# A four-layer graph network: sums per basis with batched one-hots, block copies and final squares on ScalarE

**Trace summary.** One profiled execution on the slowest core, in us unless ns is written; L12 is line 12 of the kernel. 1 busy time (PEld: TensorE's weight loads), 2 busy tenths in 40 slices (PEclk: granted clock), 3 DMA queues, 4 the chain that ended last, 5 costly groups with the idle time before them and its releaser, 6 DMA issues.

```text
span 3354.2 us, 70172 instructions
## 1 busy us (share of the span) xinstructions
PE 2472.6 (74%) x11593; PEld 1786.4 (53%) x11641; DVE 2066.2 (62%) x7308; ACT 1552.4 (46%) x4317; POOL 2302.1 (69%) x2379
## 2 busy tenths in 40 slices
PE   0899999999999997766666666665766666666666
PEld 0666666666666444555555555553544445444443
DVE  7777777777777335666666656564455555555556
ACT  1666666566566215666666666661222222222221
POOL 4677777777777006777777777774777777777771
PEclk9999999999999995666677777775676766766676
DMA  3456655665677862212112121211211122221111
GB/s 124 87 109 110 109 112 110 109 111 108 124 140 141 238 209 56 54 52 53 53 52 53 53 53 52 53 53 47 53 52 52 52 52 52 52 52 52 52 53 29
DMA packets 278996, 271.09 MB, mean 81 GB/s; under 512 B 203798, under 2 KB 220704, under 8 KB 278816
## 3 DMA queue, kind: packets, MB, share of 16 engines
q0 software_dynamic: 75264, 154.29, 21.2%
q1 hardware_dynamic: 203680, 116.24, 14.2%
HBM read 203.75 MB, written 66.61 MB: 81 GB/s over the span
## 4 chain that ended last, share of the span: by engine, by line
PE 33%; POOL 19%; issue 18%; DMA 11%; DVE 9%; ACT 4%; ACTq 3%; DVEq 2%; SPq 0%; POOLq 0%; PEldq 0%
POOL work L543 19%; PE bank L981 11%; DMA work<-node_table,stage 10%; PE bank L957 10%; PE bank L1022 4%; PE bank L1162 4%; DVE agg L1429 3%; ACT agg L671 2%; PE bank L1018 1%; ACTq L660 1%; PE bank L986 1%; PE bank L964 1%; PE bank L1086 1%; ACT stage L696 1%; DMA adjacency_weights<-agg 1%
## 5 line engine op out<-in xcount | busy, mean ns | idle before, releaser
L543 POOL DMA_INDIRECT work<-node_table,stage x2352 | 2291.2, 974 | 979.9 <-issue 829.2
L957 PE MATMUL bank<-work 128*128 128x140 f32 (+1 forms) x4704 | 1152.5, 366 | 677.2 <-DMA work<-node_table,stage 333.6
L957 PEld LDWEIGHTS bank<-work 128*128 128x128 f32 x4704 | 838.2, 237 | 935.6 <-DMA work<-node_table,stage 328.6
L981 PE MATMUL bank<-agg 128*128 128x350 f32 (+1 forms) x2352 | 815.2, 459 | 0.0
L671 ACT ACTIVATE agg<-iota,agg 128x128 f32<-128x128 f32 x1580 | 540.3, 390 | 222.9 <-issue 182.5
L1376 DVE TENSOR_TENSOR agg<-agg,bank 128x140 f32 (+1 forms) x1176 | 338.9, 288 | 492.4 <-PE bank L957 442.8
L1344 DVE TENSOR_SCALAR work<-iota,key 128x140 f32<-128x140 f32 x1580 | 410.2, 301 | 307.8 <-issue 225.9
L689 ACT ACTIVATE agg<-bank 128x350 f32 x784 | 371.1, 473 | 478.3 <-PE bank L986 235.9
L981 PEld LDWEIGHTS bank<-agg 128*128 128x128 f32 (+1 forms) x2352 | 366.2, 169 | 118.0 <-issue 5.1
L681 ACT ACTIVATE agg<-agg,cols 128x256 f32<-128x256 f32 (+1 forms) x790 | 401.6, 508 | 29.5
L1360 DVE TENSOR_SCALAR agg<-iota,agg,weight 128x350 f32<-128x350 f32 x790 | 341.4, 473 | 81.5 <-PE bank L986 80.1
(11 more groups left out here) (167 smaller groups left out, 1501.2 us busy)
## 6 DMA issues: line engine op xcount, KB each, us to landing
adjacency_weights<-agg SPq DMA_DIRECT2D x245, 240.0 KB
agg<-adjacency_weights SPq DMA_DIRECT2D x30, 1280.0 KB, 6.6
work<-node_table,stage POOLq DMA_INDIRECT x2352
agg<-in_logits SPq DMA_DIRECT2D x1, 3920.0 KB, 15.1
node_table<-work SPq DMA_DIRECT2D x48, 64.0 KB
out<-x SPq DMA_DIRECT2D x6, 256.0 KB
node_table<-hb SPq DMA_DIRECT2D x4, 320.0 KB
agg<-adjacency_weights SPq DMA_DIRECT2D x5, 132.5 KB, 2.7
```

Of the source, the lines that this page charges most:

```text
L543: return pool.indirect_dma_start(dst, None, table, bass.IndirectOffsetOnAxis(ap=index, axis=0))
L957: last = pe.matmul(ps[:, 0:n], msg[:, s, :], oh[:, s % (OHRING * GT), 0:n], start=(j == 0), stop=(j == GT - 1))
L981: last = pe.matmul(pa, lo, a, start=(j == 0), stop=(j == GT - 1 and carry is None))
```

**Starting point.**

- time, median of 3: 3352.47 us (3348.93 to 3355.3)
- profiled execution, its own time: 3356.0 us
- profiled execution, span: 3354.2 us
- TensorE, matmul, busy: 2472.6 us (74%)
- GpSimd busy: 2302.1 us (69%)
- VectorE busy: 2066.2 us (62%)
- ScalarE busy: 1552.4 us (46%)
- mean granted TensorE clock: 0.796

**Task.**

```python
def _L0_gnn_ref(x, edge_norm, bases, w_comp, edge_src, edge_dst, edge_type):
    W = jnp.einsum('rb,bio->rio', w_comp, bases)        # 8 relations from 4 bases
    msg = x[edge_src] * edge_norm[:, None]
    seg = edge_type * N + edge_dst
    agg = jax.ops.segment_sum(msg, seg, num_segments=R * N).reshape(R, N, -1)
    return jnp.einsum('rni,rio->no', agg, W)
def _L1_gnn_ref(...):      # weighted mean of neighbours, one matrix
    return x + alpha * (agg / deg @ W.T + b)
def _rgcn_layer(...):      # L2: two of these, a rectifier between; 10 relations
    mean = (sums / jnp.maximum(cnt, 1.0)[:, None]).reshape(N, NUM_REL, -1)
    return jnp.einsum('nrd,rdo->no', mean, w_rel) + x @ root + bias
def _L3_gnn_ref(...):      # mean of neighbours, then rows of unit length
    out = mean @ W_rel.T + b_rel + x[:res_size] @ W_root.T
    return out / jnp.maximum(jnp.linalg.norm(out, axis=-1, keepdims=True), 1e-12)

h = jnp.maximum(_layernorm(x, axis=-1), 0.0)
x = x + _L0_gnn_ref(h, edge_weight, L0_gnn_bases, L0_gnn_w_comp, src, dst, edge_type_8)
# and the same for L1, L2, L3
```

**Change tried.** In pass 0 the ring holds sums per basis (4) instead of per relation (8), and one slice more for the counts. The one-hot of a tile is 4 x 14 columns; its value is the edge's weight times the coefficient of its relation for the basis. VectorE builds it for eight tiles (four groups) at a time in five operations: compare the relation, multiply by the coefficients, reduce over relations, multiply by the weight, multiply by the window's one-hot. The products of a block take the four bases as they are, so the mixing of eight matrices falls away in this path. In passes 0 and 2 ScalarE takes over the copy of a block's sums and the zeroing of its slot, as it does in pass 3 before. For the last norm ScalarE squares and sums each block, in place of VectorE.

```diff
-TAKEN_BY_ACT = [3]
+TAKEN_BY_ACT = [0, 2, 3]
+SUMS = {0: NBASES, 2: R2, 3: R2}
...
 def take(engine, k, b):
-            n, q = RELS[k] + (k in COUNTS), GATHER[k] * NB
+            n, q = SUMS[k] + (k in COUNTS), GATHER[k] * NB
...
 def pe_group(pe, k, g, u, ring_no, parity, carry):
-            gi, n = GATHER[k], RELS[k] * WIN
+            gi, n = GATHER[k], SUMS[k] * WIN
-            pe.wait_ge(oh_ready, g + (gi * (NG + LAG) + 1))
+            pe.wait_ge(oh_ready, g + (oh_before[k] + 1))
-                last = pe.matmul(ps[:, 0:n], msg[:, s, :], oh[:, s % (OHRING * GT), 0:n],
-                                 start=(j == 0), stop=(j == GT - 1))
+                hot = (oh_b[:, u // HALF, s % (HALF * GT), :] if k == 0 else
+                       oh[:, s % (OHRING * GT), 0:n])
+                last = pe.matmul(ps[:, 0:n], msg[:, s, :], hot, start=(j == 0), stop=(j == GT - 1))
...
 def pe_products(pe, k, b, offset=0):
-                for r in range(R0):
-                    pe.matmul(bank[5][0:m, 0:F], S[:, r, 0:m], wts[:, r, :], start=(r == 0), stop=(r == R0 - 1))
+                for r in range(NBASES):
+                    pe.matmul(bank[5][0:m, 0:F], S[:, r, 0:m], basis[:, r, :], start=(r == 0),
+                              stop=(r == NBASES - 1))
...
 def dve_build(dve, k, g, slot):
+                dve.tensor_tensor(t8_oh[:, :, :], iota[:, 0:R0].unsqueeze(1).broadcast_to([P, tiles, R0]),
+                                  key[:, bass.ds(GT * g, tiles)].unsqueeze(2).broadcast_to([P, tiles, R0]),
+                                  ALU.is_equal).then_inc(coef_step, 1)
...
+                dve.wait_ge(coef_step, g + 1)
+                coef_on(dve.tensor_tensor(picked[:, :, :, :],
+                                          t8_oh[:, :, :].unsqueeze(2).broadcast_to([P, tiles, NBASES, R0]),
+                                          comp[:, :].rearrange("p (r c) -> p c r", c=NBASES).unsqueeze(1).broadcast_to(
+                                              [P, tiles, NBASES, R0]), ALU.mult), 2)
+                coef_on(dve.tensor_reduce(coef[:, :, :], picked[:, :, :, :], X, ALU.add), 3)
+                coef_on(dve.tensor_tensor(coef[:, :, :], coef[:, :, :],
+                                          weight[:, bass.ds(GT * g, tiles)].unsqueeze(2).broadcast_to(
+                                              [P, tiles, NBASES]), ALU.mult), 4)
+                dve.tensor_tensor(oh_b[:, h, :, :].rearrange("p s (c n) -> p s c n", n=WIN),
+                                  n_oh[:, h, :, :].unsqueeze(2).broadcast_to([P, tiles, NBASES, WIN]),
+                                  coef[:, :, :].unsqueeze(3).broadcast_to([P, tiles, NBASES, WIN]),
+                                  ALU.mult).then_inc(oh_ready, HALF)
...
-                if WEIGHTED[k]:
-                    last = dve.tensor_scalar(o, iota[:, 0:n], key[:, c], weight[:, c], ALU.is_equal, ALU.mult)
...
 def dve_gather_pass(dve, k):
-                if k == 0 and r == 0:
-                    dve_mix(dve)
...
 def dve_last(dve):
-                        link(dve.scalar_tensor_tensor(y, bank[Y_BANKS[b % len(Y_BANKS)]][0:m, 0:F],
-                                                      invdeg[0:m, b:b + 1], y, ALU.mult, ALU.add))
-                        dve.tensor_tensor_reduce(out=dist[0:m, 0, :], in0=y, in1=y, scale=1.0, scalar=0.0,
-                                                 op0=ALU.mult, op1=ALU.add,
-                                                 accum_out=rstd[0:m, b:b + 1]).then_inc(y_ready, 1)
+                        dve.scalar_tensor_tensor(y, bank[Y_BANKS[b % len(Y_BANKS)]][0:m, 0:F],
+                                                 invdeg[0:m, b:b + 1], y, ALU.mult, ALU.add).then_inc(y_ready, 1)
...
 def act_pass3(act):
-                act.wait_ge(y_ready, b1)
+                for b in range(b0, b1):
+                    m = rows(b)
+                    act.wait_ge(y_ready, b + 1)
+                    act.activation(ring_w[0:m, b * F:(b + 1) * F], h2[0:m, b, :], ACT.Square,
+                                   accum_out=rstd[0:m, b:b + 1]).then_inc(squared, 1)
+                act.wait_ge(squared, b1)
                 act.activation(rstd[:, b0:b1], rstd[:, b0:b1], ACT.Sqrt).then_inc(norm_ready, 1)
```

More of the change, by code:

```diff
@@ L123, in graph_layers @@
         msg = work[:, NB * F:NB * F + RING * GT * F].rearrange("p (s f) -> p s f", f=F)
-        oh = work[:, NB * F + RING * GT * F:].rearrange("p (s c) -> p s c", c=R2 * WIN)
+        oh_w = work[:, NB * F + RING * GT * F:]
+        oh = oh_w.rearrange("p (s c) -> p s c", c=R2 * WIN)
+        oh_b = oh_w[:, 0:2 * HALF * GT * NBASES * WIN].rearrange("p (h s c) -> p h s c", h=2, c=NBASES * WIN)
         g_msg = work[:, 0:F]
@@ L128, in graph_layers @@
         n_oh = sb("n_oh", [P, 2, HALF * GT, WIN], BF16)
+        t8_oh = sb("t8_oh", [P, HALF * GT, R0], BF16)
+        coef = sb("coef", [P, HALF * GT, NBASES])
         wts = sb("wts", [P, R2, F])
@@ L202, in graph_layers @@
         pieces = carve(PIECES * PIECE * CHUNK).rearrange("p (s b n) -> p s b n", s=PIECES, n=CHUNK)
+        picked = carve(HALF * GT * NBASES * R0).rearrange("p (s c r) -> p s c r", c=NBASES, r=R0)
         col[0] = col_pass
@@ L278, in graph_layers @@
         oh_ready = sem("oh_ready")
+        coef_step = sem("coef_step")
         seg_done = sem("seg_done")
@@ L313, in graph_layers @@
         y_ready = sem("y_ready")
+        squared = sem("squared")
         norm_ready = sem("norm_ready")
@@ L604, in graph_layers @@
         POOL_PREP = 9 + 2 * -(-NB // SLOTS)
+        OH0 = -(-(NG + LAG) // HALF) * HALF
+        oh_before = {0: 0, 2: OH0, 3: OH0 + NG + LAG}
         def take(engine, k, b):
-            n, q = RELS[k] + (k in COUNTS), GATHER[k] * NB
+            n, q = SUMS[k] + (k in COUNTS), GATHER[k] * NB
             slot = ring[:, 0:n, bass.ds(ring_place(b), P)]
@@ L845, in act_pass3 @@
             act_root4(act, NFULL)
+            act.wait_ge(zeroed, len(GATHER) * NB)
             for c in range(NC):
                 b0, b1 = c * SLOTS, min((c + 1) * SLOTS, NB)
-                act.wait_ge(y_ready, b1)
+                for b in range(b0, b1):
[4 more added lines that the diff above has]
+                act.wait_ge(squared, b1)
                 act.activation(rstd[:, b0:b1], rstd[:, b0:b1], ACT.Sqrt).then_inc(norm_ready, 1)
@@ L1016, in pe_products @@
             if k == 0:
-                for r in range(R0):
-                    pe.matmul(bank[5][0:m, 0:F], S[:, r, 0:m], wts[:, r, :], start=(r == 0), stop=(r == R0 - 1))
-                last = pe.transpose(bank[7][0:m, 0:R2], S[0:R2, R0, 0:m], ident[0:R2, 0:R2])
+                for r in range(NBASES):
+                    pe.matmul(bank[5][0:m, 0:F], S[:, r, 0:m], basis[:, r, :], start=(r == 0),
+                              stop=(r == NBASES - 1))
+                last = pe.transpose(bank[7][0:m, 0:R2], S[0:R2, NBASES, 0:m], ident[0:R2, 0:R2])
             elif k in GATHER:
@@ L1327, in dve_build, with coef_on @@
                 tiles = HALF * GT
+                def coef_on(ins, i):
+                    ins.then_inc(coef_step, 1)
+                    dve.wait_ge(coef_step, g + i)
+                dve.tensor_tensor(t8_oh[:, :, :], iota[:, 0:R0].unsqueeze(1).broadcast_to([P, tiles, R0]),
+                                  key[:, bass.ds(GT * g, tiles)].unsqueeze(2).broadcast_to([P, tiles, R0]),
+                                  ALU.is_equal).then_inc(coef_step, 1)
                 dve.wait_ge(seg_done, g + (gi * NG + HALF))
@@ L1335, in dve_build @@
                                   ALU.is_equal)
[L1337 to L1340, removed]
-                if WEIGHTED[k]:
-                    last = dve.tensor_scalar(o, iota[:, 0:n], key[:, c], weight[:, c], ALU.is_equal, ALU.mult)
-                else:
-                    last = dve.tensor_scalar(o, iota[:, 0:n], key[:, c], None, ALU.is_equal)
-            last.then_inc(oh_ready, 1)
+                dve.wait_ge(coef_step, g + 1)
[11 more added lines that the diff above has]
+                                  ALU.mult).then_inc(oh_ready, HALF)
+            if k != 0:
+                dve.wait_ge(seg_done, g + (gi * NG + RING - OHRING + 1))
+                for j in range(GT):
+                    last = dve.tensor_scalar(oh[:, (slot * GT + j) % (OHRING * GT), 0:n], iota[:, 0:n],
+                                             key[:, bass.ds(GT * g + j, 1)], None, ALU.is_equal)
+                last.then_inc(oh_ready, 1)
             if k not in BUILDS:
@@ L1372, in dve_add @@
             ps = bank[u % BANKS]
-            slices = RELS[k] + (k in COUNTS)
+            slices = SUMS[k] + (k in COUNTS)
             win = ring[:, 0:slices, bass.ds(place, WIN)]
@@ L1395, in dve_fold @@
         def dve_fold(dve, k, b):
-            q, n = b + k * NB, RELS[k] + (k in COUNTS)
+            q, n = b + k * NB, SUMS[k] + (k in COUNTS)
             tail = ring[:, 0:n, SLOTS * P:SLOTS * P + WIN]
@@ L1563, in dve_gather_pass @@
             if gi:
```

(6 more changed lines are left out.)

**Effect.** Faster: a run takes 0.64% less time than it did.

The kernel with the change takes 3329.54 us (median of four, 3328.1 to 3335.51), against 3351.84 us for the kernel before in the same comparison. The ratio is 0.9936, with a 95% interval of 0.9919 to 0.9954: 22 us faster, 0.64%.

The account below looks back on a forecast made before the run. Gathers were taken as the bound, with a floor of 1.25 us each. First pass 24 us, middle pass 4 and squares 4 sum to -32 us: 3352 - 32 = 3320 us, range 3282 to 3352.

Parts of the forecast that it names:

- I take 1.25 us as the floor of a gather: Gather passes: a gather takes at least 1.25 us, as in the last pass (780/624), against 1.31 us in the first.
- may give 4 us: Middle pass, 1.28 us a gather: moving its block copies to ScalarE may give 4 us of 22 us to the floor.
- the gathers don't shrink: First pass: gathers keep their length, so neither TensorE's nor VectorE's saving is worth its own size.
- I count half: First pass: reaching the floor would give 784 x 0.06 = 47 us; half is counted, 24 us.
- Neither saving is worth its own size, since the gathers don't shrink: First pass: TensorE's 112 to 56 columns and halved weight products, and VectorE's cheaper one-hot build, gain less than they save.
- I estimate some 1.9 us: First pass, VectorE: five batched operations for four groups take some 1.9 us, about 0.47 us a group for 0.71 us.
- It ends slower if the lighter TensorE load lets the clock fall: First pass: at the lower clock TensorE needs over 2.5 us per group, giving 3400 us; chance of slower 0.10.
- say 4 us: End of kernel: VectorE's squares hold 4.0% of a 154 us chain, 6 us; most goes, say 4 us.

**Why the prediction was right in its total and wrong in its parts.**

The forecast was 3320 us with a range of 3282 to 3352, and the kernel took 3329.54 us. The way and the range were right. The main cause of the measured gain is that ScalarE took the block copies: that line alone, put into the kernel before, gave 3329.95 us, 0.9931 of before, as much as the whole change (0.9936). ScalarE's squares give another 5 to 7 us, and the sums per basis with their batched build take 7.0 us back. That the sum came near is luck in part: the pass that was to give 24 us gave 3.1, and the one that was to give 4 gave 14.8.

1. **"I take 1.25 us as the floor of a gather": it held.** In all three gather passes GpSimd issues one gather after another, nearly always 0.30 us apart, with a median of 0.94 us each. No pass of any run went below 978 us for its 784 gathers, 1.25 us each.

2. **The middle pass "may give 4 us": the right part, sized too small by almost four.** It gave 14.8 us, most of the 22 us that stood above the floor. The forecast named no mechanism for the copies; it only counted that work leaves VectorE, and it held elsewhere that "the gathers don't shrink". They did: the gathers of this pass took 14.9 us less in all. Beside VectorE's two copies of 128x1280 (0.83 us each) a gather takes 1.30 to 1.71 us instead of 0.94, in each of the 24 blocks that are copied while gathers run. With ScalarE making the real copies, two wide copies on VectorE that nothing reads brought the kernel from 3329.95 to 3345.2 us; nine small ones that hold VectorE for the same 1.65 us left it at 3329.28 us. So it is neither VectorE's time nor a wait for the block's sums, but the wide copy itself. ScalarE's copies of the same size (1.25 and 1.27 us) do not do this: pass 3 always had them, and gathers of 946 ns on average.
   The Trainium skill (SBUF — State Buffer, the section on the two separate sides) says that VectorE and GpSimd share a port pair of the memory, that an instruction holds it to its end, and that an fp32 VectorE copy can so starve a GpSimd-issued DMA of its descriptors; a later section of the same page of the Trainium skill, on the bandwidth pool, puts the blocked side's end about 115 ns behind the copy. The traces agree in the timing: the 24 gathers end 0.12 us behind a copy. That it is descriptors which are held up, no row here shows. The Trainium skill's example grows from 620 to about 3100 ns; here the loss is small, since a gather is hit by what is left of the copies: 0.36 to 0.77 us each time, and 14.8 us / 25 blocks = 0.6 us a block over the pass.

3. **"I count half" of the first pass's distance to the floor, 24 us, for fewer TensorE columns and a cheaper build on VectorE: wrong, the pass gave 3.1 us.** This is the step that failed. The half had no rule behind it: it took for granted that less work on VectorE and TensorE means shorter gathers. VectorE's busy time in the first 1000 us did fall by 90 us, but the gathers of the pass took 787.3 us in all, against 785.7 before. Moving the copies to ScalarE, and nothing else, brought this pass down by 10.3 us (gathers 777.7 us in all), and the rest of the change took 7.2 us of that back. Without the four operations that compute the coefficients the changed kernel's pass fell by 12.3 us, to 1034.7; with one-hots built tile by tile, which take more of VectorE's time (518 us of 800 against 507), it fell by 11.1 us. Even so no run gave more than 15.4 us here (1050.1 to 1034.7).
   Part of what the batch adds lies beside its own operations, with gathers of up to 1.5 us. More of it lies at work that both kernels have, the one-hots of 350 columns: gathers that end 0.11 to 0.13 us behind one are 14.1 us longer than usual with the batch, 4.5 us in the kernel before and 1.1 us with only the copies moved. So where VectorE's instructions fall against the gathers counts too; that the batch moves them there is read from the traces and was not tried by itself.

4. **"Neither saving is worth its own size, since the gathers don't shrink" (fewer TensorE columns and products, a cheaper build): the first half held, the reason did not.** TensorE was busy 20 us less in the first 1000 us and the number of gathers in it stayed. With one-hots tile by tile at half the columns, pass 0 was 3.9 us shorter than with only the copies moved and 112 columns. The build's saving turned into a loss. But gathers do shrink, when the right work leaves VectorE.

5. **"I estimate some 1.9 us" for the batch of four groups: right.** It took 220 + 600 + 420 + 205 + 625 ns = 2.07 us.

6. **"It ends slower if the lighter TensorE load lets the clock fall": it fell a little and cost nothing that shows.** The mean granted clock of 100 to 1100 us went from 0.99 to 0.97. With the computing of the coefficients left out it was 0.97 too, from 200 to 1000 us, and pass 0 was 12.3 us shorter; with one-hots tile by tile it was 0.96 and pass 0 was 11.1 us shorter. So the clock was not what held pass 0 up.

7. **The squares, "say 4 us" at the end: right, somewhat low.** Last gather to end went from 72.3 to 66.3 us, and with the squares put back it was 71.9 us and the kernel took 3336.95 us, 7.4 us more. VectorE's turn of four blocks became 1.07 us shorter (4.46 to 3.39 us).

What stays open: what share each of the batched operations has in the longer gathers, and why pass 2, with the same code, took 996.3 us in one trace and 986.1 us in another; the longer one had 64 gathers of over 1.1 us and the other 13. Single times of one kernel lay up to 22 us apart where extra small copies were put into the changed kernel, 13.5 us where the computing of the coefficients was left out, and 1.1 us where only the copies had moved. That this comes from where VectorE's work falls against the gathers was not tried.

**What to carry to other kernels.**

When indirect gathers issued by GpSimd set the pace, look at the duration of the gather instructions and at what VectorE does beside the long ones; VectorE's slack says nothing about that. Move wide copies and fills to ScalarE, even where it takes half as long again. Be slow to batch small VectorE operations into few wide ones there: a smaller busy time of VectorE can come with a longer pass.

**What the runs showed of the hardware.**

- A VectorE copy of 128x1280 fp32 lengthens the gather beside it: beside two of them, 1.64 us, one gather took 1.69 us where 0.94 is usual, and it ended 0.12 us behind them. In pass 2 of the kernel before the same was so in all 24 blocks that were copied while gathers ran. Nine copies of 128x1 over the same 1.65 us left the gather beside them at 0.94 us.
- The wait can fall on VectorE as well: in pass 0 of the kernel before the first copy of a block, 128x1152, took 1.34 to 1.35 us, and in pass 2, with 128x1280, 0.83 us in 20 of 24 blocks. What held it was not tried.
- The one-hots of 350 columns (two in 0.83 us) came with gathers of up to 1.24 us that ended 0.12 us behind them. Beside the batched build, operations with two inputs and a reduction of 0.19 to 0.62 us each, one gather took 1.26 us.
- Busy time misleads here: the wide copies and the small ones held VectorE equally long, and the totals were 15.9 us apart.
